# Attention and expert kernel: ScalarE issues the two transfers of a unit's rows of maxima

**Profile.** One profiled execution on the slowest core, in us unless ns is written; L12 is line 12 of the kernel. 1 busy time (PEld: TensorE's weight loads), 2 busy tenths in 40 slices (PEclk: granted clock), 3 DMA queues, 4 the chain that ended last, 5 costly groups with the idle time before them and its releaser, 6 DMA issues.

```text
span 592.6 us, 11746 instructions
## 1 busy us (share of the span) xinstructions
PE 505.3 (85%) x3737; PEld 220.4 (37%) x3738; DVE 435.2 (73%) x1013; ACT 395.0 (67%) x879; POOL 263.4 (44%) x537
## 2 busy tenths in 40 slices
PE   6549999589999998999899989989999726999960
PEld 5202233123332332333233223322332316999950
DVE  5499999386997798789679957988892343767750
ACT  3207888278877786887687668768778504788850
POOL 2631513152565266446525642614234161377774
PEclk9858999799999999999899979998999956999985
DMA  6654218731161153115212611351100022122200
GB/s 155 193 168 134 59 38 276 224 89 38 41 207 43 37 177 110 38 38 187 65 38 76 179 35 36 122 161 43 38 21 2 1 63 51 46 69 57 62 33 15
DMA packets 48657, 51.35 MB, mean 87 GB/s; under 512 B 8174, under 2 KB 36305, under 8 KB 48604
## 3 DMA queue, kind: packets, MB, share of 16 engines
q1 hardware_dynamic: 45612, 45.93, 26.4%
q0 software_dynamic: 2272, 4.24, 2.1%
q10 hardware_dynamic: 720, 0.53, 0.3%
HBM read 28.64 MB, written 22.00 MB: 85 GB/s over the span
## 4 chain that ended last, share of the span: by engine, by line
PE 56%; DMA 11%; DVE 11%; SPq 9%; POOL 5%; issue 5%; ACT 2%; POOLq 0%; DVEq 0%; ACTq 0%
PE ps L1390 16%; PE ps L1355 11%; PE ps L1370 7%; PE ps L1380 7%; DVE negm L841 6%; DMA q_low<-mrow 5%; SPq L346 3%; DMA out<-oT,out_number 3%; PE ps L1491 2%; PE ps L1604 2%; SPq L488 2%; DMA ks<-k_rows 2%; PE ps L1613 2%; PE ps L1460 1%; POOL out L740 1%
## 5 line engine op out<-in xcount | busy, mean ns | idle before, releaser
L841 DVE TENSOR_REDUCE negm<-ps 128x1 f32<-128x512 f32 x480 | 306.0, 682 | 55.6 <-PE ps L1355 53.2
L1165 ACT ACTIVATE probs<-ps 128x512 f32<-128x512 f32 x512 | 272.2, 601 | 97.1 <-PE ps L1380 97.0
L1355 PE MATMUL ps<-ks,qs 64*128 64x512 bf16 x512 | 187.5, 406 | 24.4 <-DMA ks<-k_rows 14.1
L1380 PE MATMUL ps<-q_low,k_low 64*128 64x512 bf16 x512 | 149.8, 386 | 11.8 <-DMA q_low<-mrow 11.8
L1370 PE MATMUL ps<-qs,ks 64*128 64x512 bf16 x512 | 153.7, 390 | 0.0
L1390 PE MATMUL ps<-probs,vs 128*32 128x512 f32 x1024 | 139.8, 619 | 0.4 <-ACT probs L1165 0.4
L1355 PEld LDWEIGHTS ps<-ks,qs 64*128 64x128 bf16 x512 | 46.5, 96 | 158.0 <-DVE negm L841 83.0
L1380 PEld LDWEIGHTS ps<-q_low,k_low 64*128 64x128 bf16 x512 | 46.7, 96 | 44.2 <-DMA q_low<-mrow 14.8
L637 POOL CAST negm_p<-negm 128x16 bf16<-128x16 f32 x32 | 6.3, 197 | 124.8 <-DVE negm L841 115.6
L1285 ACT ACTIVATE rest<-ps,probs 128x128 f32<-128x128 f32 x156 | 44.9, 379 | 12.4 <-PE ps L1604 12.2
L740 POOL DMA_INDIRECT out<-oT,out_number x36 | 36.6, 1016 | 15.3 <-issue 10.7
(11 more groups left out here) (180 smaller groups left out, 570.9 us busy)
## 6 DMA issues: line engine op xcount, KB each, us to landing
qs<-q_rows SPq DMA_DIRECT2D x63, 128.0 KB
ks<-k_rows SPq DMA_DIRECT2D x63, 128.0 KB
q_rows<-parts SPq DMA_DIRECT2D x14, 384.0 KB, 3.5
k_rows<-parts SPq DMA_DIRECT2D x14, 384.0 KB, 4.6
probs<-routed SPq DMA_DIRECT2D x39, 65.0 KB, 1.8
x_sb<-z SPq DMA_DIRECT2D x8, 256.0 KB, 5.4
w_sb<-w SPq DMA_DIRECT2D x1, 2048.0 KB, 9.9
q_rows<-parts SPq DMA_DIRECT2D x7, 256.0 KB, 4.1
```

Of the source, the lines that this page charges most:

```text
L841: V.tensor_reduce(negm[:, v % 2, i % 2, i // (2 * QB), i // 2 % QB:i // 2 % QB + 1], ps[:, dve_bank("max", v, i), :], AX.X, ALU.max, negat ...
L1165: A.activation(probs[:, GRP * (kc % 2) + head, :], ps[:, act_bank("exp", s, i), :], ACT.Exp, scale=SCALE)\
L1355: T.matmul(ps[:, bank, :], qs[r, g, j, P * qb:P * (qb + 1)], ks[r, g, j, :], start=True, stop=True).then_inc(sm["max_ok"], 1)
L1380: T.matmul(ps[:, act_bank("exp", s, i), :], k_low[r, b % 2, g, j, keys], q_low[r, b % 2, g, j, :], start=False, stop=True).then_inc(sm["sc ...
```

**Old kernel.**

- median of 3 runs: 597.75 us (591.42 to 599.25)
- the profiled execution: 594.37 us, its span 592.6 us
- mean granted clock of TensorE: 0.927
- PE busy: 505.3 us (85% of the span)
- DVE busy: 435.2 us (73%)
- ACT busy: 395.0 us (67%)
- POOL busy: 263.4 us (44%)

**Reference program.**

```python
zn = (z - mu) / jnp.sqrt(var + 1e-05) * ln_w + ln_b
qkv = (zn @ W_qkv + b_qkv).reshape(b, n, 3, H, DH)
...
scores = jnp.einsum('bhqd,bhkd->bhqk', q, k) * scale
attn = jax.nn.softmax(scores, axis=-1)
msa = jnp.einsum('bhqk,bhkd->bhqd', attn, v)
...
out = msa_cat @ W_proj + b_proj
return z + out
```

**Change tried.** The two transfers of a unit's rows move from SyncE's program to ScalarE's. `mrow_out` becomes a function of the engine that issues; in the loop SyncE no longer calls it. ScalarE calls it in key block 2 of a unit, after the first two of the four exponentials, for the rows of the next unit. The transfers of unit 0's rows stay with SyncE. What is moved, from where and to where, and the semaphores are the same.

```diff
+        def mrow_out(eng, v):
+
+            eng.wait_ge(sm["mrow_ok"], v + 1)
+            for half in range(2):
+                r = HALF * half + DH
+                n = MROW // 2
+                eng.dma_start(q_low[r:r + PARTS, v // NG % 2, v % NG, :, :], mrow[n * half:n * (half + 1), :])\
+                   .then_inc(mrow_in[v % NG], 16)
...
-            def mrow_out(v, g):
-                sp.wait_ge(sm["mrow_ok"], v + 1)
-                for half in range(2):
...
-            mrow_out(0, 0)
+            mrow_out(sp, 0)
...
-                    if not (last and g == NG - 1):
-                        mrow_out(s + 1, (g + 1) % NG)
...
                         exps(s, kc, 0)
                         exps(s, kc, 1)
+                        if kc == ROWS_AT + 1 and s + 1 < UNITS:
+                            mrow_out(act, s + 1)
```

**After the run.** The edit saved 3.5% of the run time.

The changed kernel takes 574.62 us (571.93 to 575.9), the kernel before in the same comparison 595.12: a ratio of 0.9648, with an interval from 0.9564 to 0.9732. The profiled execution takes 575.07 us with a span of 573.3, so 19.3 us less than the 594.37 and 592.6 of before. The lines of the code have moved: L1381 is the old L1380, L1356 the old L1355, L349 the issue of the rows, L1164 the exponentials.

The account below looks back on a forecast made before the run. A chain of waits, 56% TensorE, was taken as the bound, with SyncE's queue and DMAs setting the end: 594.4 - 11.8 - 4.4 - 9.1 + 5.0 + 1.1 + 1 = 576.2, forecast 576, range 566 to 592 (own range 569 to 581).

Parts of the forecast that it names:

- five stalls, units 10 to 26: TensorE's waits for the rows at a unit's first matmul reading `q_low`, all predicted to go: 10.1 us gained.
- clock after stalls: TensorE's slower clock in stretches after two waits for the rows, predicted to return to 1.00: 4.4 us gained.
- sixth stall: The remaining one of six TensorE waits for the rows (11.8 us together), predicted to go: 1.7 us gained.
- seventh place: Weights queued behind unit 4's rows delay the next unit's loads; starting them earlier removes 6.79 us waiting, 2.3 slow clock: 9.1.
- unit 3 +1.1: Eight exponentials run there without idle time on ScalarE, so its pair of issues was to cost 1.1 us.
- rows of unit 4: These rows now travel beside the weights; predicted cost 1 us, between 0 and 3.
- ScalarE's pair in eight units: Exponentials delayed by two issues exceed the 0.46 us slack, making TensorE 0.62 us late per unit: 5.0 us lost.
- the next two are late by 1.57 - 0.49 = 1.08 us: A block's third and fourth exponentials wait behind ScalarE's 1.57 us pair, less 0.49 us overlapped with the preceding exponential.
- `b1t` ends near 95.8 and the loads go at 97.6: On SyncE's queue, weights starting 6.7 us earlier let the next unit's loads land at 104.8 instead of 111.57.
- The first: ScalarE's issue is held up behind SyncE's, at `b1t` in unit 3 and beside the stores: 590 us, chance 0.25.
- The second: DMA backlog, not SyncE's order, decides, so the six waits for the rows stay: 592 us, chance 0.14.
- The third: ScalarE becomes the bound at 1.51 us per issue: 604 us; change loses from 1.36 us per issue; chance 0.11.

Follow-up runs that it names:

- the run with the weights late again: Changed kernel, with SyncE waiting for the copied rows of unit 4 ahead of the experts' weights and nowhere else: 575.27 us, ratio 0.9758 to the kernel before.
- The exchange on SyncE alone: Kernel before, with SyncE storing the next batch's parts before it waits for the rows, in each batch's first group; ScalarE issues nothing: 582.01 us, ratio 0.984.
- the second run of the changed kernel: The changed kernel measured once more, unaltered, beside the follow-up runs: 574.16 us, ratio 0.9732 to the kernel before.

**Why the prediction came out as it did.**

The time was forecast at 576 and is 574.6, inside the range. That the rows leave SyncE's way and the stalls go was right. But four terms of the sum were wrong in size, one of them with a wrong cause, and it is luck that their errors, with the 3.0 us outside the units, nearly cancelled.

| Term on record | us on record | us measured, and where |
|---|---|---|
| five stalls, units 10 to 26 | -10.1 | -12.0: units 8 and 9 fall from 25.05 to 23.60, 1.45 for a wait of 1.08; the other four 0.37 or 0.38 more than their waits |
| clock after stalls | -4.4 (two places) | -5.3 (three): 14.37 and 15.64 fall to 12.96 each, unit 26 from 11.53 to 10.29 |
| units 3 to 5: sixth stall -1.7, seventh place -9.1, unit 3 +1.1, rows of unit 4 +1 | -8.7 | -6.3: 46.53 to 40.22 |
| ScalarE's pair in eight units | +5.0 | +1.1: 0.76 in unit 30 and 0.29 in unit 15; none of the eight units |
| all 31 units | -18.2 | -22.3 (the rest, about +0.3, lies in units 10 and 14) |

Outside the units the profiled execution took 3.0 us more, which leaves its gain of 19.3.

**What bounds the kernel, and the stalls: right.** The stores start at GpSimd's product, 4.5 us sooner, as worked out. The loads gain about as much against their unit. Of the two reasons that the prediction gave, the earlier stores are shown to be enough, with all issues on SyncE: all six stalls go, at the price of a new one. The earlier issue on ScalarE isn't shown by itself: with SyncE's wait kept 2.9 of 11.8 us are left, but there SyncE's stores too go 1.6 us sooner. The clock is less regular than the sum had it. It fell after the stalls ahead of units 18, 22 and 26, and stayed at 1.00 after those ahead of units 6, 10 and 14, of which the last (2.17 us) was longer than that ahead of unit 18 (1.80).

**ScalarE's issues: the price of one was right, what they cost PE was mis-sized.** One takes 0.72 us, against 0.75 assumed. The step that failed is "the next two are late by 1.57 - 0.49 = 1.08 us" and the 0.62 us that eight units were to lose by it. The sequencer goes further ahead than that row let me see. Both issues run under the first two exponentials and the idle time is 0.69 us. Units 8 and 9 show PE busy for 23.59 of 23.60 us, and units 1 and 29, two of the eight, which had no stall, take 11.90 and 11.57 us as before. Unit 30 loses 0.76, unit 15 loses 0.29, and unit 3 at most 0.1 (units 3 to 5 take 35.52 with the pair and 35.40 without, with the weights spread). So about 1.2 us was paid of the 6.1 on record. That the concern was real shows in the run with four issues: its second pair costs 0.8 us per unit.

**The seventh place: the cause failed.** The step "`b1t` ends near 95.8 and the loads go at 97.6" missed twice. `b1t`'s issue took 13.51 us instead of 11.67, so the loads go at 100.63, 18.2 us after unit 3 begins, where the prediction's 97.6 is 16.5 us after it. And the run with the weights late again gains the same with most of their earlier start undone, so the 9.1 us can't be put down to it. There 3.9 us of the wait went because PE arrives later, held up for the rows of unit 4, and 2.5 us because the loads land sooner.

**The rows of unit 4: the right place, too small a cost.** They were given 1 us beside the weights. PE waits 2.42 us for them, and units 4 and 5 then take 26.05 us at a clock of 0.93 where they take 24.14 with the weights spread: another 1.9. That the weights hold the rows up is shown by that run, in which the wait is gone.

**The rivals.** The first, ScalarE held up behind SyncE, falls with the pair at 89.35: 0.72 us each inside SyncE's 13.51. The Trainium skill (Perfetto Trace Analysis, section DMA Instruction — HWDGE) has the descriptor generator shared and locked while one sequencer uses it. The rows agree at most beside stores, where one issue took 1.50 us; beside `b1t` they show no wait. The second, rows still late, falls in the old places (0.36 us is left in one) and holds in a new one, unit 4. The third, ScalarE as the bound, falls by the 0.72 us, under its break-even of 1.36.

**What was to show it.** The stores, the wait at L1355 and the issue times came as announced, the wait for another reason. L1381 still waits in unit 4, and the clock is 0.93 there instead of 1.00.

**What to carry to other kernels.**

Look first at what a queue's program order holds behind a wait. The exchange on SyncE alone came to 582.01 us and gained less than the move to ScalarE (574.16), as the rows of unit 5 came to stand behind the weights. With the 4 MB of weights cut in parts both ways come out nearly alike, 566.98 us on SyncE and 568.52 with the issues on ScalarE. If a compute engine must issue, put the issue behind instructions that still run, and no more issues than these cover; two were nearly free here, two more cost 25 us, and the same two right behind the copy they wait for cost 17.7 us (each against the second run of the changed kernel). When a wait disappears, see if its place has a successor before its removal is put down to the edit.

**What was not expected of the hardware.**

ScalarE's queue starts an issue 0.21 us after the exponential ahead of it has begun, so two issues of 0.72 us cost the engine 0.69 us and not 1.44. An issue on ScalarE needs 0.72 us while SyncE's own issue stands for 13.51 us, but up to 1.50 us beside SyncE's stores. The issue of the same `b1t` took 11.13 to 13.51 us behind the 4 MB of weights, longest when these started early, and 0.61 and 0.62 us in the two runs with the weights spread. Two VectorE instructions that take 0.18 and 0.19 us in the changed kernel took 1.16 and 1.08 us beside GpSimd's product.
